# Storing query and key parts once per copy, and moving the key chain to the front of the turn

**Profile.** One profiled execution on the slowest core, in us unless ns is written; L12 is line 12 of the kernel. 1 busy time (PEld: TensorE's weight loads), 2 busy tenths in 40 slices (PEclk: granted clock), 3 DMA queues, 4 the chain that ended last, 5 costly groups with the idle time before them and its releaser, 6 DMA issues.

```text
span 1498.3 us, 34269 instructions
## 1 busy us (share of the span) xinstructions
PE 1106.8 (74%) x9664; PEld 807.2 (54%) x9664; DVE 1024.6 (68%) x2752; ACT 621.4 (41%) x1489; POOL 623.9 (42%) x896
## 2 busy tenths in 40 slices
PE   3688888888853468778787777878777776599960
PEld 1364545455432346555555555656555554599960
DVE  3777878787744567787777877777777763455547
ACT  2434354444411145455454544545444444244430
POOL 0612222221224245565555655555555534344430
PEclk9989999999975689999899999889998997799995
DMA  7000000000002232332332323232232310112228
GB/s 215 15 5 7 4 7 7 4 7 4 7 4 40 57 74 59 64 81 52 73 59 64 73 49 80 51 70 60 63 74 49 74 35 14 45 56 58 56 70 247
DMA packets 87810, 79.85 MB, mean 53 GB/s; under 512 B 12355, under 2 KB 79587, under 8 KB 84358
## 3 DMA queue, kind: packets, MB, share of 16 engines
q1 hardware_dynamic: 83398, 70.17, 21.1%
q0 software_dynamic: 4352, 8.96, 1.8%
HBM read 51.44 MB, written 26.86 MB: 52 GB/s over the span
## 4 chain that ended last, share of the span: by engine, by line
PE 27%; DMA 22%; SPq 8%; DVE 6%; issue 5%; POOL 1%; ACT 1%; DVEq 0%; POOLq 0%; ACTq 0%
DMA ks<-parts_dram 15%; PE PS L1728 4%; DMA parts_dram<-parts 4%; PE PS L1715 4%; SPq L966 3%; PE PS L1556 2%; PE PS L1560 2%; PE PS L1543 2%; PE PS L1507 2%; SPq L961 2%; PE PS L1614 2%; PE PS L1520 1%; DVE nm L1241 1%; PE PS L1725 1%; PE PS L1628 1%
## 5 line engine op out<-in xcount | busy, mean ns | idle before, releaser
L1241 DVE TENSOR_REDUCE nm<-PS 128x2 f32<-128x512 f32 (+1 forms) x384 | 259.0, 686 | 141.5 <-PE PS L1560 112.6
L1109 ACT ACTIVATE pexp<-PS 128x512 f32<-128x512 f32 x384 | 215.2, 596 | 137.1 <-PE PS L1520 99.7
L1029 POOL TENSOR_SCALAR_AFFINE_SELECT pexp<-pexp 128x512 f32<-128x512 f32 x256 | 164.0, 641 | 248.8 <-ACT pexp L1109 240.9
L1556 PE MATMUL PS<-above_sb,ident_b 128*128 128x512 bf16 x128 | 60.7, 474 | 139.3 <-DMA ks<-parts_dram 139.3
L1543 PE MATMUL PS<-pexp,v 128*32 128x256 f32 (+1 forms) x2048 | 115.1, 344 | 0.8 <-ACT o_sb L1115 0.5
L1092 POOL DMA_INDIRECT y_dram<-rt,to x68 | 65.2, 959 | 102.9 <-ACT rt L1200 81.2
L1568 PE MATMUL PS<-ks,qs 128*128 128x256 bf16 x512 | 97.7, 273 | 0.0
L1556 PEld LDWEIGHTS PS<-above_sb,ident_b 128*128 128x128 bf16 x128 | 14.4, 112 | 149.3 <-issue 90.4
L560 PE MATMUL PS<-qg_bd,kg 128*128 128x512 f32 x128 | 62.6, 634 | 26.9 <-DVE sg L425 25.1
L1520 PE MATMUL PS<-qs,ks 128*128 128x256 bf16 x512 | 79.2, 277 | 4.3 <-DMA qs<-negmax_dram 4.1
L1543 PEld LDWEIGHTS PS<-pexp,v 128*32 128x32 f32 x2048 | 55.2, 113 | 49.1 <-issue 26.0
(11 more groups left out here) (236 smaller groups left out, 2980.9 us busy)
## 6 DMA issues: line engine op xcount, KB each, us to landing
parts_dram<-parts SPq DMA_DIRECT2D x64, 192.0 KB, 2.1
ks<-parts_dram SPq DMA_DIRECT2D x192, 64.0 KB
qs<-parts_dram SPq DMA_DIRECT2D x32, 192.0 KB
pexp<-rows_dram SPq DMA_DIRECT2D x68, 64.5 KB, 1.8
mod_bc<-rowmod_dram SPq DMA_DIRECT2D x32, 128.0 KB, 6.3
qs<-parts_dram SPq DMA_DIRECT2D x32, 128.0 KB
o_sb<-y_dram SPq DMA_DIRECT2D x16, 256.0 KB, 3.8
out<-pexp SPq DMA_DIRECT2D x16, 256.0 KB, 3.7
```

The costliest lines, as they stand in the source:

```text
L1029: pool.affine_select(out=buf, in_=buf, compare_op=ALU.is_ge, fill=0.0, base=0, pattern=[[0, 4], [1, P]], channel_multiplier=-1).then_inc(S ...
L1109: act.activation(pexp[:, hg % 2, x * 512:(x + 1) * 512], PS[:, PB[g % 2], :], ACT.Exp, scale=float(MD) ** -0.5).then_inc(S["prob_ready"], 1)
L1241: dve.tensor_reduce(to, PS[:, XB[g % 2], :].rearrange("p (h k) -> p h k", h=heads), AX.X, ALU.max, negate=True)\
L1556: pe.matmul(bank.rearrange("p (h k) -> p h k", h=4), ident_b[:, :], above[:, :].unsqueeze(1).broadcast_to([P, 4, P]), start=True, stop=Fal ...
```

**Old kernel.**

| what | value |
|---|---|
| time before, median of 3 runs | 1494.64 us (1487.64 to 1497.11) |
| the profiled execution, its own time | 1500.12 us |
| its span in the profile | 1498.3 us |
| PE busy | 1106.8 us (74%) |
| DVE busy | 1024.6 us (68%) |
| ACT busy | 621.4 us (41%) |
| POOL busy | 623.9 us (42%) |
| hardware DMA queue q1 | 70.17 MB, 21.1% of 16 engines |
| chain that ended last, DMA `ks<-parts_dram` | 15% of the span |
| chain that ended last, DMA `parts_dram<-parts` | 4% |
| chain that ended last, sync queue line 966 | 3% |

**Task.**

```python
def mla_attention(x, Wq, Wdkv, Wuk, Wuv, Wo, ln_g, ln_b):
    b, t, _ = x.shape
    q = (x @ Wq.T).reshape(b, t, N_HEADS, HEAD_DIM).transpose(0, 2, 1, 3)
    latent = layernorm(x @ Wdkv.T, ln_g, ln_b)
    k = (latent @ Wuk.T).reshape(b, t, N_HEADS, HEAD_DIM).transpose(0, 2, 1, 3)
    v = (latent @ Wuv.T).reshape(b, t, N_HEADS, HEAD_DIM).transpose(0, 2, 1, 3)
    q = apply_rope(q)
    k = apply_rope(k)
    scores = jnp.einsum('bhqd,bhkd->bhqk', q, k) / np.sqrt(HEAD_DIM)
    causal = jnp.tril(jnp.ones((t, t), dtype=bool))
    scores = jnp.where(causal, scores, -jnp.inf)
    attn = jax.nn.softmax(scores, axis=-1)
    out = jnp.einsum('bhqk,bhkd->bhqd', attn, v).transpose(0, 2, 1, 3).reshape(b, t, D_MODEL)
    return out @ Wo.T
```

**Patch.** Each part is stored by a DMA of its own as soon as it is there, into every row group of `parts_dram` that is to hold a copy of it, so that `parts_dram` has the 48 rows of a stack; query and key stacks are then loaded by one DMA each instead of three and six. The row order of the pairs changes with it. In the key chain (rotate, add, split) every step stands earlier in its engine's order: the rotation at the end of the turn before, the sum on GpSimd ahead of its mask, the first part in slot 0, the rest in slots 1 and 2. On TensorE the transposes of slot 0 go ahead of the first maximum scores; on DVE the maxima are spread differently over the slots, and the addition of the attention's output (r_res) stands behind slot 2's maxima. Context that did not change is cut.

```diff
--- before.py
+++ after.py
@@ -36,6 +36,10 @@
...
 MROWS = 3
+Q_PARTS = (0, 0, 0, 1, 2, 1)
+K_PARTS = (1, 2, 0, 0, 0, 1)
@@ -729,7 +733,7 @@
...
     SLOTS = 8
-    MAXIMA = ((0,), (1,), (2, 3), (4,), (5, 6), (7, 8), (9, 10), (11,))
+    MAXIMA = ((0,), (1,), (2, 3), (4, 5), (6, 7), (8, 9), (10, 11), ())
@@ -836,7 +840,7 @@
...
-        parts_dram = nc.dram_tensor("parts_dram", (B, 2, 3 * MD, MH, T), BF16, kind="Internal").ap()
+        parts_dram = nc.dram_tensor("parts_dram", (B, 2, KROWS, MH, T), BF16, kind="Internal").ap()
         negmax_dram = nc.dram_tensor("negmax_dram", (B, 3, MH, T), BF16, kind="Internal").ap()
@@ -925,10 +929,13 @@
...
-            def parts_store(s, x):
-                wait(sp, "parts_ready", s, x + 1)
-                sp.dma_start(parts_dram[bass.ds(s.n, 1), x].rearrange("o (a d) h t -> (o d h) a t", a=3),
-                             parts[:, :, x, :]).then_inc(parts_out[x], 16)
+            def part_store(s, x, a):
+                wait(sp, ("p0_ready", "p1_ready", "parts_ready")[a], s, x + 1)
+                at = [n for n, part in enumerate((Q_PARTS, K_PARTS)[x]) if part == a]
+                step = at[1] - at[0] if len(at) > 1 else 1
+                rows = parts_dram[bass.ds(s.n, 1), x].rearrange("o (a d) h t -> (o d h) a t", d=MD)
+                sp.dma_start(rows[:, at[0]:at[-1] + 1:step, :],
+                             parts[:, a:a + 1, x, :].broadcast_to([P, len(at), T])).then_inc(parts_out[x], 16)
@@ -936,36 +943,37 @@
...
                       .then_inc(mod_in, 16)
+                if on_(STACK):
+                    part_store(i + STACK, 1, 0)
                 if on_(PROB):
...
                     wait(sp, "nT_ready", s)
-                    dst = negmax_dram[bass.ds(s.n, 1)]
-                    sp.dma_start(dst.rearrange("o a h t -> (o a h) t"), nT[:, :]).then_inc(negmax_out, 16)
+                    maxima = negmax_dram[bass.ds(s.n, 1)]
+                    sp.dma_start(maxima.rearrange("o a h t -> (o a h) t"), nT[:, :]).then_inc(negmax_out, 16)
+                if on_(STACK):
+                    part_store(i + STACK, 1, 1)
+                    part_store(i + STACK, 1, 2)
+                if on_(PROB):
+                    s = i + PROB
                     sp.wait_ge(negmax_out, 16 * (s.n + 1))
...
                     sp.dma_start(qs[s.par][KROWS:KROWS + 3, :, :].rearrange("r h t -> r (h t)"),
-                                 dst.rearrange("o a h t -> (o a) (h t)")).then_inc(negmax_in, 16)
+                                 maxima.rearrange("o a h t -> (o a) (h t)")).then_inc(negmax_in, 16)
                 if on_(STACK):
                     s = i + STACK
-                    parts_store(s, 1)
-                    for x in range(2):
-                        sp.wait_ge(parts_out[x], 16 * (s.n + 1))
+                    sp.wait_ge(parts_out[0], 48 * (s.n + 1))
                     wait(sp, "prob_mm", s + -3)
...
                     sin = stack_in[s.par]
-                    src = parts_dram[bass.ds(s.n, 1)].rearrange("o a r h t -> (o a) r (h t)")
-                    q, k = src[0], src[1]
                     qd, kd = (x[:, :, :].rearrange("r h t -> r (h t)") for x in (qs[s.par], ks[s.par]))
                     sp.dma_start(qd[KROWS:KROWS + MROWS, :], qd[P - MROWS:P, :]).then_inc(sin, 16)
-                    sp.dma_start(qd[0:24, :], q[0:24, :]).then_inc(sin, 16)
-                    sp.dma_start(qd[24:40, :], q[0:16, :]).then_inc(sin, 16)
-                    sp.dma_start(qd[40:48, :], q[0:8, :]).then_inc(sin, 16)
-                    for row, part in ((0, 0), (8, 0), (16, 0), (24, 1), (32, 1), (40, 2)):
-                        sp.dma_start(kd[row:row + 8, :], k[part * 8:part * 8 + 8, :]).then_inc(sin, 16)
+                    sp.dma_start(qd[0:KROWS, :], parts_dram[bass.ds(s.n, 1), 0].rearrange("o r h t -> (o r) (h t)"))                      .then_inc(sin, 16)
+                    sp.wait_ge(parts_out[1], 48 * (s.n + 1))
+                    sp.dma_start(kd[0:KROWS, :], parts_dram[bass.ds(s.n, 1), 1].rearrange("o r h t -> (o r) (h t)"))                      .then_inc(sin, 16)
                 if on_(PROJ):
-                    parts_store(i + PROJ, 0)
+                    for a in range(3):
+                        part_store(i + PROJ, 0, a)
             def body_and_biases(i, on_):
@@ -1039,10 +1047,10 @@
...
                     lag, p = probability_step(j)
+                    if j == 0 and on_(STACK):
+                        rotated(i + STACK, 1)
                     if on_(lag):
                         keys_after_queries(i + lag, p // 2, p % 2)
-                    if j == 0 and on_(STACK):
-                        rotated(i + STACK, 1)
                     if j == 1 and on_(NORM):
@@ -1117,7 +1125,7 @@
...
                 if not isinstance(s.n, int) or s.n >= 1:
-                    act.wait_ge(parts_out[x], 16 * s.n)
+                    act.wait_ge(parts_out[x], 48 * s.n)
                 act.activation(parts[:, a, x, :], src[:, x, :], ACT.Copy).then_inc(S[done], 1)
@@ -1145,6 +1153,8 @@
...
                         copied(s, "onTp", ("wo_mm", s + -1), onT[:, :], PS[:, MB, T:2 * T], "onT_ready")
+                    if j == 0 and on_(STACK):
+                        part(i + STACK, 1, 0, rt, "rt_ready", "p0_ready")
                     if j == 1 and on_(PROB):
@@ -1153,11 +1163,9 @@
...
                     if j == 1 and on_(STACK):
-                        part(i + STACK, 1, 0, rt, "rt_ready", "p0_ready")
+                        part(i + STACK, 1, 1, rr, "rr1_ready", "p1_ready")
                     if j == 2 and on_(LATE):
                         values_out(i + LATE, 0)
-                    if j == 2 and on_(STACK):
-                        part(i + STACK, 1, 1, rr, "rr1_ready", "p1_ready")
                     if j == 3 and on_(TAIL):
@@ -1321,7 +1329,7 @@
...
                 if not isinstance(s.n, int) or s.n >= 1:
-                    dve.wait_ge(parts_out[x], 16 * s.n)
+                    dve.wait_ge(parts_out[x], 48 * s.n)
                 dve.tensor_tensor(parts[:, 2, x, :], rr[:, x, :], parts[:, 1, x, :], ALU.subtract)\
@@ -1330,8 +1338,10 @@
...
                         largest_in_parts(i + PROB)
-                    if j == 0 and on_(STACK):
-                        rotate(i + STACK, 1, "k_mm")
+                    if j == 1 and on_(STACK):
+                        rest_of(i + STACK, 1)
+                    if j == 2 and on_(STACK):
+                        last_part(i + STACK, 1)
                     if j == 1 and on_(NORM):
@@ -1342,8 +1352,6 @@
...
                                               ALU.subtract, ALU.mult).then_inc(S["f_xn"], 1)
-                    if j == 2 and on_(STACK):
-                        rest_of(i + STACK, 1)
                     if j == 3 and on_(PROJ):
@@ -1371,14 +1379,6 @@
...
                         place_rows(i + ROUTE)
-                    if j == 2 and on_(TAIL):
-                        s = i + TAIL
-                        wait(dve, "wo_mm", s)
-                        h = r_res[:, bass.ts(s.n, TB), :]
-                        dve.tensor_tensor(h, h, PS[:, RB, 0:T].rearrange("p (t d) -> p t d", t=TB), ALU.add)\
-                           .then_inc(S["r_ready"], 1)
-                    if j == 3 and on_(STACK):
-                        last_part(i + STACK, 1)
                     if j == 3 and on_(PROJ):
@@ -1387,10 +1387,18 @@
...
                         choose(i + TAIL)
+                    if j == 7 and on_(PROJ):
+                        rotate(i + PROJ, 1, "k_mm")
                     if j == 7 and on_(LATE):
...
                         maximum(i + MAXI, g)
+                    if j == 2 and on_(TAIL):
+                        s = i + TAIL
+                        wait(dve, "wo_mm", s)
+                        h = r_res[:, bass.ts(s.n, TB), :]
+                        dve.tensor_tensor(h, h, PS[:, RB, 0:T].rearrange("p (t d) -> p t d", t=TB), ALU.add)\
+                           .then_inc(S["r_ready"], 1)
                     if j == 7 and on_(NORM):
@@ -1549,7 +1557,7 @@
...
                 if g == 0:
-                    pe.wait_ge(stack_in[s.par], 160 * (s.uses + 1))
+                    pe.wait_ge(stack_in[s.par], 48 * (s.uses + 1))
                 wait(pe, "max_ready", s, g + 1 - 2)
@@ -1684,9 +1692,12 @@
...
                             scores_for_exp(i + lag, p // 2, x)
+                    if j == 0:
+                        chains(i, on_, j)
                     for g in MAXIMA[j][:1] if on_(MAXI) else ():
                         scores_for_max(i + MAXI, g)
-                    chains(i, on_, j)
+                    if j > 0:
+                        chains(i, on_, j)
                     for g in MAXIMA[j][1:] if on_(MAXI) else ():
```

**Predicted.** The keys' arrival was taken to close each attention turn; with the wait gone, VectorE's limit left 3.0 to 3.3 us over 32 turns, 96 to 106 us off 1494.6: 1394 us, 8 in 10 between 1355 and 1435.

**Outcome.** The kernel now needs 7.2% less time.

| | median | range | ratio to before |
|---|---|---|---|
| before | 1494.49 us | 1487.64 to 1497.11 | 1 |
| with the change | 1386.32 us | 1384.62 to 1389.02 | 0.928 [0.925, 0.931] |

The change takes 108 us away, in the attention's turns. From the sync queue's copy within the query stack, issued once a turn, one turn took (1043.4 - 685.6)/15 = 23.85 us before and (1054.9 - 687.0)/18 = 20.44 us after, in the middle of the stage; 32 times the difference of 3.41 us is 109 us.

The account below looks back on a forecast made before the run.

Parts of the forecast that it names:

- That the keys close the turn: Attention turn: the keys' arrival closes it, 13.4 us from the last key part's store to the first maximum-score matmul.
- that the wait would go: TensorE before the first maximum-score matmul: its 4.35 us a turn of waiting for keys should be gone.
- Both terms: Key path: seven part loads fewer, some 3 us, and the chain started earlier, about 3 us; some 6 us gained.
- 0.46 us for an issue: Sync queue: the last load issue took 0.46 us, so seven loads fewer save some 3 us.
- 3 us for the chain: Key chain: rotation behind the previous turn's sums, last part from slot 3 to front of slot 2, about 3 us.
- That stores double fitted: DMA: stores write 768 KB a turn instead of 384 KB, which fits with the engines 31% busy.
- How much of 4.35 us comes back: Attention turn: DVE can lose only about 3.0 us of score waits, so 3.0 to 3.3 us a turn come back.
- the 3.3: Attention turn: upper end of the 3.0 to 3.3 us gain, 96 to 106 us over 32 turns.
- other outcome, 1356 us: Attention turn: if TensorE's and DVE's work overlap better than now, all 4.35 us go, giving 1356 us.
- The way to the other side: Key chain at the turn's busy front: two 2.0 us waits stop DVE each turn, about 1520 us; slower 0.04.

**Why the prediction was right in the time and wrong in a step.**

**The main cause.** The kernel before waited for its keys: TensorE stood idle 4.35 us in each of 32 turns until the key stack had landed. The change takes that wait away, and the 108 us come from there (1494.5 to 1386.3 us; 3.41 us of a turn of 23.85). With only the new stores and loads put into the old kernel the wait was gone and the kernel took 1361.0 us; with only the new order of the engines, and the old transfers, the wait was gone too, at 1397.1 us. Each half is enough.

**That the keys close the turn, and that the wait would go: right.** The prediction took 13.4 us from the store of the last key part to the first maximum scores, and some 3 us each from fewer loads and an earlier chain, against 4.35 us of waiting. After the change the keys land some 7.2 us after that store, and 8.5 us before TensorE asks. Both terms were about half of what came: the way from the store to the keys fell from 13.3 to 7.2 us, and the store's distance to TensorE's need grew from 9.0 us (13.4 less 4.35 of waiting) to 15.7. So it had not seen that either half was enough: together they move the keys by about 13 us relative to the need, three times what was wanted. (Its 0.46 us for an issue is the distance between the last two, at 832.51 and 832.97; its 3 us for the chain had no row.) That stores double fitted, as said: the DMA share of the turns rose from 0.31 to 0.41.

**How much of 4.35 us comes back: the number was near, its reason was not.** The prediction said that VectorE, 18 us busy in a turn, could lose no more than its own 3.0 us of waiting for the first scores, so 3.0 to 3.3 us a turn and 1394 us. This step failed: the one wait was taken as the limit. (It measures 2.88 us a turn, 42.2/350 x 23.85, in the middle of the stage; the 3.3 had no row.) With only the new stores and loads the turn fell by 23.85 - 19.55 = 4.30 us, nearly all of the 4.35 that the prediction gave as its other outcome, 1356 us, and VectorE's idle time from 5.60 to 1.46 us. Its waits for the attention's output (0.80 us a turn) and for GpSimd's norm (0.30) went with the one for the scores (VectorE's waits, 700 to 1050 us: total, times, longest). Before:

```profile
DVE nm L1241 <- PE PS L1560: 42.2, 39, 3.1
DVE r_res L1378 <- PE PS L1635: 11.8, 15, 0.8
DVE nm L1241 <- PE PS L1568: 11.7, 15, 0.9
DVE xn L1343 <- POOL ln_rs L1022: 4.4, 15, 0.5
DVE hits L1292 <- DVE hit L1288: 2.4, 15, 0.2
```

With only the new stores and loads:

```profile
DVE nm L1244 <- PE PS L1571: 12.3, 24, 0.7
DVE hits L1295 <- DVE hit L1291: 2.8, 18, 0.2
```

The changed kernel's 3.41 us are those 4.30 less 0.89 that the new order costs. That the figure was near is luck: too low a limit and a cost that was not in the sum met there.

**TensorE's clock was left out.** Before, TensorE idled 4.74 us ahead of 816.37, and its granted clock over the turns was 0.91; after, with no such gap, 1.00. Twice behind the gap a mask matmul and four 128x128 score matmuls took (timeline of the kernel before):

```profile
818.41 0.63 PE L1556 MATMUL PS<-above_sb,ident_b 128*128 128x512 bf16 x1
818.84 0.63 PE L1560 MATMUL PS<-ks,qs 128*128 128x128 bf16 x4
...
821.66 0.38 PE L1556 MATMUL PS<-above_sb,ident_b 128*128 128x512 bf16 x1
821.88 0.39 PE L1560 MATMUL PS<-ks,qs 128*128 128x128 bf16 x4
```

The first pair ran at the 1.2 GHz level (granted clock 0.50 from 818.4 to 820.0 us), the second, 3 us later, at 2.4 (0.98 from 820 to 822 us, 1.00 from 822 to 826). TensorE's busy time in one turn fell from 18.28 to 17.55 us with the same matmuls, so part of what VectorE waited for was probably TensorE running slowly behind its own wait; no run holds the clock apart from the wait. The Trainium skill, TensorE: Matmul & The Clock Gate, Part 1, says that the throttled clock is the default and activity releases it; the trace agrees, with 0.50 behind the gap and 1.00 once the matmuls had run on.

**The way to the other side: there, but small.** The prediction feared that the key chain, moved to the busiest part of the turn, would stop VectorE for 4.0 us a turn. It costs 0.9: with the maxima's distribution and TensorE's order put back the changed kernel took 1390.6 us, and with the chain put back as well, so that only the new stores and loads are left, 1361.0. So the cost is in the chain's move. The order of the key stores on the sync queue moved with it, but is not needed: with the new order of the engines and the sync queue as it was before, old transfers included, a turn was 20.44 us as well. How the cost splits is open. The changed kernel's VectorE has instructions that take longer beside GpSimd (the two scalings that write a1 675 ns instead of 284), and a wait for GpSimd of 6.7 us in 17 turns, 0.39 us each, that is not there in the middle of the stage with only the new stores and loads. But moving the key rotation behind the scalings did not help: the kernel took 1399.8 us, the scalings still 605 ns, and other VectorE instructions became longer. The theory that those two scalings cost the 25 us between 1361.0 and 1386.3 fell with that run.

**What bounds the turn now: open.** A reduction of 0.68 us added to VectorE's turn cost nothing in the kernel before (1496.4 against 1495.0 us) and 30 us in the changed one (1416.5 against 1386.3). But some 21 of the 30 us lie in six turns that are 3.5 us longer, with VectorE idle for 2.3 to 3.0 us at the loop's jump back and instructions being loaded; the other turns in the middle of the stage kept their length (20.5 us), and VectorE's work in them hardly grew (18.1 and 18.5 us against 18.3 to 18.5), as a conversion behind the reduction took 170 ns instead of 582. That VectorE's work sets the turn is thus not shown by it. With the key rotation moved, VectorE worked 0.49 us longer in a turn and the turn was 0.56 us longer, which fits but does not show it. VectorE is busy 18.4 of 20.44 us, TensorE 17.5; the turn also goes through hand-overs between them.

**What to carry to other kernels.**

When one transfer closes a software-pipelined turn, take the whole way from the last producer to the consumer, issues and store included, compare it with the wait, and apply one remedy first: a second one that hits the same wait gives nothing more there and may cost elsewhere (1386.3 us for both, 1361.0 for one). What a removed wait is worth isn't bounded by the one wait of the next-busiest engine: other waits behind it, and a clock that was low because of it, go too. An engine's instructions moved to where they are ready early may meet another engine's work there; compare the mean times of unchanged instructions before and after. When a probe adds an instruction, look at each turn and not only at the total: here most of its price was not the instruction's work.

**What the runs showed of the hardware.**

Issuing is work. Ten loads kept the sync queue from 828.82 to 833.25 us, 4.4 us, in the kernel before, three from 789.23 to 790.88 us, 1.65 us, after; that is 2.8 of the 6 us by which the way from the last part's store to the keys grew shorter.

Some VectorE instructions take longer beside GpSimd's: the same 128x128 scaling took 278 ns in the median with only the new stores and loads and 526 with the whole change, and when VectorE's key rotation, and with it GpSimd's sum, was moved behind the scalings, other VectorE instructions became longer. Others did not: the added reduction took 671 to 678 ns beside GpSimd's mask. The Trainium skill, SBUF — State Buffer, section Who interferes with whom, says that a VectorE instruction in a mode that uses two ports shuts out GpSimd or is shut out by it for a whole instruction, whoever comes first, and lists tensor_scalar and cast among those that can. The scalings and casts of this trace agree (278 to 526 ns; 181 to 631); which instruction held the ports no row shows.

One more instruction in a loop can cost far more than its length: with a reduction of 0.67 us added to VectorE's loop of the changed kernel the profile shows 62 packets of one instruction queue (q14) instead of 32, and a wait of 2.3 to 3.0 us at each of the loop's six jumps back. The same reduction in the kernel before left that queue at 33 packets (32 without it) and brought no such wait.
